# Every second output store issued by ScalarE on a DMA queue of its own

**Profiler page.** How to read it: one execution, slowest core, us unless ns; L and a number is a source line. 1 busy time by engine, 2 the same in 40 slices (tenths; PEclk the granted TensorE clock), 3 DMA queues, 4 the chain that set the end, 5 groups by cost and what they waited for, 6 DMA issues and landing times.

```text
span 672.5 us, 7566 instructions
## 1 busy us (share of the span) xinstructions
PE 580.3 (86%) x3136; PEld 318.1 (47%) x3136; DVE 596.2 (89%) x992; ACT 98.1 (15%) x97; POOL 8.2 (1%) x17
## 2 busy tenths in 40 slices
PE   4989997899988998899997999879997989999960
PEld 3554453545435454454544545354453644545430
DVE  1989998899989999799997999789997989999990
ACT  2111110111101111020111102111020111102000
POOL 0000000000000000000000000000000000000000
PEclk9999999999999999799998999989999899999995
DMA  8999999999999999999999999999999999999997
GB/s 348 433 431 435 431 420 428 427 439 430 422 433 428 431 437 418 415 434 432 430 419 432 430 430 436 403 435 430 430 424 424 431 434 424 437 429 430 428 436 333
DMA packets 13058, 285.44 MB, mean 424 GB/s; under 512 B 1616, under 2 KB 1632, under 8 KB 2144
## 3 DMA queue, kind: packets, MB, share of 16 engines
q1 hardware_dynamic: 11088, 272.37, 94.9%
q0 software_dynamic: 1936, 12.59, 4.5%
HBM read 24.91 MB, written 260.05 MB: 424 GB/s over the span
## 4 chain that ended last, share of the span: by engine, by line
DMA 68%; DVE 26%; PE 2%; issue 1%; ACT 0%; DVEq 0%
DMA y<-ring 68%; DVE ring L279 26%; PE psum L208 1%; DMA x_sb<-x 1%; PE psum L193 0%; ACT x_t L263 0%; ACT x_t L261 0%; ACT x_t L262 0%; DVEq L250 0%; DVEq L111 0%
## 5 line engine op out<-in xcount | busy, mean ns | idle before, releaser
L279 DVE TENSOR_TENSOR ring<-psum,x_sb 128x256 f32<-128x256 f32 (+14 forms) x992 | 596.2, 676 | 58.1 <-DMA y<-ring 43.4
L208 PE MATMUL psum<-w_sb,x_t 64*128 64x512 f32 (+7 forms) x2880 | 545.3, 497 | 63.0 <-DVE ring L279 46.8
L208 PEld LDWEIGHTS psum<-w_sb,x_t 64*128 64x128 f32 x2880 | 290.0, 190 | 300.4 <-DVE ring L279 234.1
L261 ACT COPY x_t<-psum 128x1024 f32<-128x1024 f32 x32 | 32.4, 1012 | 523.7 <-PE psum L193 523.7
L193 PEld LDWEIGHTS psum<-ident,x_sb 128*128 128x128 f32 x256 | 28.1, 143 | 31.8 <-DVE ring L279 25.4
L193 PE MATMUL psum<-ident,x_sb 128*128 128x128 f32 x256 | 35.8, 284 | 7.2 <-DMA x_sb<-x 5.5
L262 ACT COPY x_t<-psum 64x1024 f32<-64x1024 f32 x32 | 32.3, 1009 | 0.4
L263 ACT COPY x_t<-psum 64x1024 f32<-64x1024 f32 x32 | 32.1, 1004 | 0.4
L301 POOL DMA_DIRECT2D x_sb<-x x9 | 6.2, 691 | 489.7 <-DVE ring L279 489.7
L261 ACT ACT_TABLE_LOAD x1 | 1.3, 1283 | 0.7 <-PEq L318 0.7
L291 POOL DMA_DIRECT2D words<-x x2 | 1.3, 628 | 0.3 <-issue 0.3
## 6 DMA issues: line engine op xcount, KB each, us to landing
y<-ring SPq DMA_DIRECT2D x64, 3968.0 KB, 17.9
x_sb<-x POOLq DMA_DIRECT2D x3, 2048.0 KB, 30.0
x_sb<-x POOLq DMA_DIRECT2D x3, 2016.0 KB, 31.5
w_sb<-w SPq DMA_DIRECT2D x4, 1024.0 KB, 12.6
x_sb<-x SPq DMA_DIRECT2D x3, 1024.0 KB, 24.5
w_sb<-w SPq DMA_DIRECT2D x2, 1280.0 KB, 19.2
w_sb<-w SPq DMA_DIRECT2D x1, 768.0 KB, 7.7
x_sb<-x SPq DMA_DIRECT2D x1, 544.0 KB, 4.6
```

What stands on the lines that cost most here:

```text
L208: product = nc.tensor.matmul(in_psum(slot, lo, hi), x_t[rows, entry(LEFT[lo], h), :], w_sb[rows, col:col + (hi - lo) * D], start=True, sto ...
L261: nc.scalar.copy(x_t[:, same, :], turned)
L279: last = nc.vector.tensor_tensor(in_ring(at + lo - first, hi - lo), in_psum(n % SLOTS, lo, hi), right_factors(tile, lo, hi), ALU.mult)
```

**Old kernel.**

| what | value |
|---|---|
| time, median of 3 | 675.36 us (674.67 to 675.54) |
| time of the profiled execution | 674.27 us |
| its span in the trace | 672.5 us |
| TensorE busy | 580.3 us (86%) |
| VectorE busy | 596.2 us (89%) |
| ScalarE busy | 98.1 us (15%) |
| moved by DMA | 285.44 MB, mean 424 GB/s |
| HBM read, written | 24.91 MB, 260.05 MB |

**Reference program.**

```python
def _L0_rec_ref(inputs, W):          # inputs (2048, 32, 64), W (496, 64, 64)
    F = inputs.shape[1]
    idx_i, idx_j = np.triu_indices(F, k=1)
    vi = inputs[:, idx_i, :]
    vj = inputs[:, idx_j, :]
    vidots = jnp.einsum('bpd,pde->bpe', vi, W)
    return vidots * vj
```

**Change tried.** Of a tile's four stores, c = 0 and 2 stay with SyncE. Stores c = 1 and 3 are issued by ScalarE, on the DMA queue that its issues go to. `store` becomes a function of the engine. ScalarE comes to store 1 in its place for product fill 15 and to store 3 in its place for fill 30, and waits there for VectorE's last fill of the chunk. Semaphores, ring and chunk sizes stay.

```diff
+        def store(engine, tile, c):
+            last = ((c + 1) * CHUNK - 1) // FILL
+            by_vector = PLACE["products", tile, last]
+            engine.wait_ge(freed[by_vector % SLOTS], by_vector // SLOTS + 1)
+            r = (tile * STORES + c) % RING
+            engine.dma_start(y[tile, c, :, :], in_ring(r * CHUNK, CHUNK)).then_inc(stored[r], 16)
+
         @block.sync
         def _(sp):
...
-            def store(tile, c):
-                last = ((c + 1) * CHUNK - 1) // FILL
-                by_vector = PLACE["products", tile, last]
-                sp.wait_ge(freed[by_vector % SLOTS], by_vector // SLOTS + 1)
-                r = (tile * STORES + c) % RING
-                sp.dma_start(y[tile, c, :, :], in_ring(r * CHUNK, CHUNK)).then_inc(stored[r], 16)
...
             for tile in range(TILES):
-                for c in range(STORES):
-                    store(tile, c)
+                for c in range(0, STORES, 2):
+                    store(sp, tile, c)
...
         @block.scalar
         def _(act):
             for n, (kind, tile, which) in enumerate(ORDER):
-                if kind == "turn":
+                if kind == "products":
+
+                    for c in range(1, STORES, 2):
+                        if which == ((c + 1) * CHUNK - 1) // FILL:
+                            store(nc.scalar, tile, c)
+                else:
                     lo, hi = which
```

**Outcome.** The edit cost 0.64% of the run time.

The kernel takes 679.66 us (678.8 to 680.6) against 675.38 us (674.67 to 675.54) before: 1.0064 times as long, 95% interval 1.0051 to 1.0076, or 4.3 us slower. The profiled execution took 680.28 us, its span is 678.5 us; that of before took 674.27 us with a span of 672.5 us, so the two traces differ by 6.0 us, somewhat more than the medians.

A forecast was written before the change was run, and what follows sets the result against it. The prediction took the DMA engines to bound the kernel throughout. With 0 for the bytes, 0 for VectorE and under 1 us for issue and tail, it forecast 675.4 us, between 673 and 681.

The forecast's parts named there:

- The DMA engines bound the kernel throughout, and no byte is added: Whole kernel: DMA engines busy from first to last, 285.44 MB at about 430 GB/s need 664 us; the change adds 0.
- ScalarE can issue in its order without being late: Store issues moved to ScalarE: it works only 98 us, so 32 of 64 issues there cause no delay.
- On two queues the older store lands later and the younger at about the same time: Two outstanding stores share the DMA engines: the older lands some microseconds later, the younger at about the same time.
- The DMA engines don't run dry, since store c sits behind store c-2, whole, with over 10 us of work against the 9.3 us of the next fill: When store c-2 releases VectorE, store c queued behind it was to outlast the next fill, so VectorE's uneven waits cost 0.
- the sum: Predicted change of the whole kernel: 0 for the bytes, 0 for VectorE, under 1 us for issue and tail.
- a mean (664 us over 64 stores, loads included: Time per store with its share of the loads, given as 10.3 us; a store takes 17.9 us to land.
- Slots that come free late and in bunches are the strongest way to a slower end, 0.2 us for each of 64 stores: Ring slots: refill exceeds the 10 us backlog and DMA engines idle, about 688 us; any slower end had chance 0.24.
- The last byte leaves when it did, under 1 us for issue and tail: Kernel's end: the last stores share the engines too, but the end doesn't move; under 1 us for issue and tail.
- the range: Forecast for the whole kernel's time: between 673 and 681 us around 675.4 us.
- the rival that was held unlikely: The slower end through late, bunched ring slots, about 688 us; chance of any slower end 0.24.

**Why the prediction missed the slower time.**

The main cause of the 4.3 us: with two queues two stores in flight share the 16 DMA engines, so the older lands later, its ring place comes free later, and with only three places the next store is issued when the stores in flight are done or nearly done. The DMA engines, which set the time, then stand partly idle. The largest single case is in the opening, where the rate fell to 277 GB/s from 50 to 60 us (430 before). There the trace loses 4.4 of the 6.2 us by which it is behind that of before at the 280th MB. One store is enough for it. With only the first tile's second store on ScalarE's queue the kernel took 678.84 us, 3.7 us more than the 675.15 us of before. It isn't the only case: with the first tile on one queue and two queues from then on it took 678.52 us, 3.4 us more, lost in small pieces. That it is the reserve and not the rate is shown by stores of half the size in a ring of six places: there two queues took 679.54 us and one queue 679.12 us, 0.4 us apart. How each small piece comes about is not shown: after the change, the engines' idle time behind the opening is only 0.4 us of the 1.8 us lost there, and the rest shows as longer recorded times of rows. The two parts don't add up (3.7 and 3.4 us apart, 4.3 us together); why the pieces behind the opening are smaller once the opening has had its gap is open.

Point by point:

- *The DMA engines bound the kernel throughout, and no byte is added.* Right: 285.43 MB moved, and VectorE's and TensorE's busy times unchanged. A single 31,744-byte row of a store took 1,175 ns (median of the packets) before and after. A bound resource is only as good as its supply, though; that was the weak place.
- *ScalarE can issue in its order without being late.* Right: its busy time is 98.1 us as before, and its issue of 0.34 us comes at 62.84 us, as the chunk is done.
- *On two queues the older store lands later and the younger at about the same time.* Right: the first store landed at 52.0 us, not 43.8, and the second at 53.2 us both times. The Trainium skill, page "DMA: Bandwidth & Descriptors", section "Queues, rings and completion order", says that each DMA engine goes round-robin over the queues that have work; the trace agrees, with 29.17 us from issue to landing where one queue gave 19.54.
- *The DMA engines don't run dry, since store c sits behind store c-2, whole, with over 10 us of work against the 9.3 us of the next fill.* This is the step that failed, in both halves. Store c was not yet issued: 124 pairs are 7.75 fills of 16, and for three of a tile's four stores the last fill reaches into the ring place for which VectorE waits. In the opening the third store was issued at 53.48 us, 1.5 us after the first had landed. One queue has this late issue too (45.29 us after a landing at 43.8), but there 108 of the second store's 128 rows were still to end, 7.9 us of work. And the numbers were too close: a store alone takes 9.4 us (8 rows on each engine at 1,175 ns), not over 10; 0.84 us pass from an issue to the first row (53.48 to 54.32 us), which the sum left out; and the refill after a long wait took more than 9.3 us. With that straddling fill cut in two at the chunk's end, so that a whole store was queued, the next chunk, slowed by TensorE's low clock, came 10.75 us after the release, the rate fell to 40 GB/s from 60 to 62 us, and the kernel took 680.11 us; the same cut with one queue took 675.48 us. The prediction took a mean (664 us over 64 stores, loads included, which is 10.4 and not 10.3 us) for the length of one store.
- *Slots that come free late and in bunches are the strongest way to a slower end, 0.2 us for each of 64 stores.* The right mechanism, held unlikely and, if it came, sized three times too large: 4.3 us in place of about 13, most of it in one event in the trace.
- *A low granted clock, which the prediction didn't name.* The clock was 0.5 of full (1.2 GHz) from 44 to 58 us, after TensorE had stood idle since about 42 us, and VectorE then waited 0.44 us for it. From the third store's issue to the fourth's it took 9.36 us (53.48 to 62.84), and 8.81 us before (45.29 to 54.10). So the slow restart lengthens the refill behind the gap by some 0.5 us (an estimate); the gap itself came before it, as the rows in flight ran out from 50.8 us on, before TensorE had anything to do. With the straddling fill cut the low clock counts for more: some 1.4 us of the 10.75 us, without which the gap from 60 to 62 us would hardly have been there (an estimate).
- *The opening.* The prediction reasoned about a steady state, with both queues alike. At the start they were not: SyncE's queue still had loads ahead of its first store, which was issued at 22.84 us and began at 31.9 us; ScalarE's had none, and the second store, issued at 32.22 us, began at 36.0 us instead of 41.3.
- *The last byte leaves when it did, under 1 us for issue and tail.* Right for the tail: at the 280th MB the trace is 6.2 us behind, and its span is 6.0 us longer.

The time lay inside the range, and a change of 0.64% is small; but the sum came to no change, and the 4.3 us are well clear of the spread of the times. The price was carried by the range and by the rival that was held unlikely, not by the sum. The Trainium skill, the same page, section "Issuing engines are not separate DMA queues", says that DMAs from several engines run on the same 16 and interleave, and that issuing from several saves only the sequencers' time. The runs agree for the rate (0.4 us apart where stores are plentiful), but here the interleaving had a price of 4.3 us, and there was no issue time to save: SyncE issued a store in 0.33 us and otherwise waited, for VectorE above all.

**What to carry to other kernels.**

Where a short ring of buffers feeds a saturated store stream, as here, one queue is the better order: the oldest store gets the whole bandwidth and its buffer is free the soonest. With six half-size places the order made 0.4 us of difference. Before splitting such a stream, list what is issued at the moment the oldest buffer comes free, with fills that straddle two buffers and with the opening's loads, and compare it with the refill's time after a wait and the time from issue to first row; a mean per transfer is too coarse for that. The gap in this saturated stream wasn't regained: one store on another queue cost 3.7 of 675 us.

**What the runs showed of the hardware.**

- The DMA busy share hides such losses. With the first tile on one queue the share was 1.00 both from 200 to 300 us and from 100 to 200 us, but the rate 421 and 429 GB/s. The GB/s column is the one to read. The busy time of the stored rows beyond 1,175 ns each adds up to 5.3 us per engine in the kernel before and to 8.3 us after the change. Two rows of different queues recorded at once on one engine would explain that; it isn't shown, since the records don't name the engine and the share exceeds 1.00 in windows of one queue too.
- Half-size stores cost 3.5 us of 675 on one queue. A row of 15,872 bytes took 592 ns, and half of 1,175 ns is 587.5; 4.5 ns more on each of 16 rows per engine, and 9 ns for one more semaphore write, are 81 ns for the same bytes, or 5.2 us over 64 times. This estimate is the right size for the delay behind the kernel before, which grew evenly to 4.1 us at the 280th MB; why it isn't the whole 5.2 us is open.
- The 16 engines don't end a store together. Before, its semaphore writes lay 3.8 us apart on average from first to last, and 6.2 us at most; with the first tile on one queue and two queues from then on, 4.6 us and 9.6 us. A ring place comes free with the last of them.
- A store's first row starts 0.84 us after its issue where no row is in flight (53.48 to 54.32 us after the change; 0.83 to 0.84 us at the least in each of the kernels in which stores of full size went to two queues).
